# Attention's first steps run among the last groups of the stage before, and the first FFN blocks among its last output projections

## What was changed

Steps -4 to -1 of attention are now called from the loop of the stage before on TensorE, VectorE and ScalarE: of layer 0 with the 8 last key, value and query groups of stage A between their operations, of layer 1 with the 8 W2 blocks of chunk 3 of layer 0 between them; three tables say which group stands at which place. Steps 16 to 19 are gone: their output projections stand behind the first four W1 blocks of chunk 0, and the sums, the statistics and the normalization of chunk 0 for the FFN stand in steps 12 to 15. Scratch is laid out anew so that the buffers of both stages live at once (attention's output of chunk 3, the normalized chunk 0 and its squares share the weight region RQ), PSUM banks are given out accordingly, and in stage A the squares of a chunk stand between the gates of the next. GpSimd issues the W2 loads two per step in steps 0 to 5, three W1 blocks in steps 6 to 8 and two more at step 13 and behind step 15, where it issued the first 14 together ahead of step -4.

```diff
...
@@ -90,8 +90,6 @@
     m.carry = sb(st, "carry", [128, 8], F32)
 
     y = ExitStack()
-    m.Av = sb(y, "Av", [128, 12 * VW])
...
     m.nr = sb(y, "nr", [128, N], F32)
     m.Mx = sb(y, "Mx", [128, 4 * 65], FP16)
     m.mt = [sb(y, f"mt{i}", [128, 8], F32) for i in range(2)]
+    m.Av = sb(y, "Av", [128, 12 * VW])
...
@@ -111,19 +111,21 @@
     y.close()
 
     a = ExitStack()
+    a.enter_context(nc.sbuf_tensor("pad_a", [128, 11556], BF16))
     m.g = sb(a, "gate", [128, 8 * N])
     m.kb = [sb(a, f"kb{i}", [128, N]) for i in range(2)]
     m.kv = [sb(a, f"kv{i}", [128, N], F32) for i in range(2)]
     m.kvs = [sb(a, f"kvs{i}", [128, N], F32) for i in range(2)]
     m.tq = [sb(a, f"tq{i}", [128, N]) for i in range(2)]
-    m.sqa = sb(a, "sqa", [128, 8 * N])
+    m.sqa = m.RO
     a.close()
 
     f = ExitStack()
+    m.SQ = sb(f, "SQ", [128, 8 * N])
     m.HN = sb(f, "HN", [128, 8 * N])
+    m.gl = [sb(f, f"gl{i}", [128, N]) for i in range(2)]
+    f.enter_context(nc.sbuf_tensor("pad_f", [128, 2340], BF16))
     m.HG = sb(f, "HG", [128, NB * N])
-    m.SQ = sb(f, "SQ", [128, 8 * N])
-    m.gl = [sb(f, f"gl{i}", [128, N]) for i in range(2)]
     f.close()
...
         return m.RW[:, o:o + 2048]
 
-    def oT(l, c):
-        return ring(88 * l + 3 + c % 2)
+    RQ3 = m.RQ[:].rearrange("p (j n) -> p j n", j=DJ)
+
+    def oT(l, c, g):
+        if c == 3:
+            return RQ3[:, g, 0:N]
+        return ring(88 * l + 3 + c % 2)[:, N * g:N * (g + 1)]
...
-    def hn(c, j, w=1):
-        t = m.RQ if c == 0 else m.HN
-        return t[:, N * j:N * (j + w)]
+    def hn(c, j):
+        return RQ3[:, j, N:2 * N] if c == 0 else m.HN[:, N * j:N * (j + 1)]
+
+    def hns(c, j0, j1):
+        return RQ3[:, j0:j1, N:2 * N] if c == 0 else by(m.HN[:, N * j0:N * j1], j1 - j0)
+
+    def sq0(j0, j1):
+        return RQ3[:, j0:j1, 2 * N:3 * N]
...
+    PE_WORK = {(-4, "V"): (0, 1), (-3, "V"): (2,), (-2, "SSq"): (3,), (-2, "Rq"): (4,),
+               (-2, "SSk"): (5,), (-2, "Rk"): (6,), (-1, "SSq"): (7,)}
+    VE_WORK = {(-4, "RBq"): (0, 1), (-3, "RBq"): (2,), (-3, "QHq"): (3,), (-2, "RBq"): (4,),
+               (-2, "QHk"): (5,), (-2, "RBk"): (6,), (-2, "m1A"): (7,)}
+    SE_WORK = {(-4, "VE"): (0, 1), (-3, "VE"): (2,), (-2, "LNq"): (3,), (-2, "SQk"): (4,),
+               (-2, "LNk"): (5,), (-1, "SQq"): (6,), (-1, "LNq"): (7,)}
     HEADROWS = ((0, 64), (64, 128))
     PB, SB, RB = (6, 6), (7, 0), (7, 1)
+    WB = (7, 4)
...
-    def pe_stage_a(pe):
+    def pe_stage_a(pe, att):
...
+            if c < 3:
+                groups = ((1, e % 2, ("a_k", n - 1), "p_k"), (2, 2 + e % 2, ("v_kv", n - 1), "p_v"),
+                          (0, 6 + e % 2, ("v_t", n - 1), "p_q"))
             else:
-                pe.wait_ge(s["a_k"], n - 1)
-            for which, b, done, event in ((1, e % 2, None, "p_k"), (2, 2 + e % 2, "v_kv", "p_v"),
-                                          (0, 6 + e % 2, "v_t", "p_q")):
-                if done is not None and n >= 2:
-                    pe.wait_ge(s[done], n - 1)
+                groups = ((1, 2, ("a_k", n), "p_k"), (2, 3, ("v_kv", n), "p_v"),
+                          (0, 4 + e % 2, ("v_t", n - 1), "p_q"))
+                if e == 0:
+                    pe.wait_ge(s["a_mu"], 3)
+                    pe.wait_ge(s["v_va"], 3)
+            for which, b, done, event in groups:
+                if done[1] > 0:
+                    pe.wait_ge(s[done[0]], done[1])
...
-            for e in range(8):
-                qkv(c, e)
+            if c < 3:
+                for e in range(8):
+                    qkv(c, e)
+
+        def meanwhile(i, at):
+            for e in PE_WORK.get((i, at), ()):
+                qkv(3, e)
+
+        for i in range(-4, 0):
+            att.step(i, meanwhile)
...
     def pe_att(pe, l):
         nth = lambda i: 16 * l + i + 1
         odd = lambda i: 12 * l + i - 3
         if l == 0:
-            held = {0: [("a_k", 32)], 1: [("a_k", 32)], 2: [("v_kv", 32)], 3: [("v_kv", 32)],
-                    4: [("a_mu", 3)], 5: [("v_va", 3)], 6: [("v_t", 32)], 7: [("v_t", 32)]}
+            held = {0: [("a_g", 32)], 1: [("a_g", 32)], 2: [("a_k", 32)], 3: [("v_kv", 32)],
+                    4: [("v_t", 32)], 5: [("v_t", 32)], 6: [("v_t", 24)], 7: [("v_t", 24)]}
         else:
-            pe.wait_ge(s["v_x3"], 32)
-            held = {}
+            held = {0: [("v_hg", 88)], 1: [("v_hg", 88)], 2: [("v_hg", 88)], 3: [("v_hg", 88)],
+                    4: [("v_x3", 32)], 5: [("v_x3", 32)], 6: [("v_x3", 24)], 7: [("v_x3", 24)]}
...
+        def ffn_sum_x():
+            take(6, ("a_mu", ln_f(l, 0) + 1))
+            pe.wait_ge(s["v_wa0"], 16 * l + 4)
+            pe.wait_ge(s["v_wa1"], 16 * l + 4)
+            for j in range(DJ):
+                ins = pe.matmul(bank(6), m.ones[:], xts(j, 0), start=(j == 0), stop=(j == 7))
+            ins.then_inc(s["p_sx"], 1)
+
+        def ffn_sum_squares():
+            take(6, ("v_va", ln_f(l, 0) + 1))
+            for j in range(DJ):
+                pe.wait_ge(s["a_fs"], 11 * l + j + 1)
+                ins = pe.matmul(bank(6), m.ones[:], RQ3[:, j, 2 * N:3 * N], start=(j == 0), stop=(j == 7))
+            ins.then_inc(s["p_sum"], 1)
+
+        def extra(i, at):
+            if l == 0 and (i, at) == (0, "SSq"):
                 stage_a_sums()
-            if i == 16:
-                ffn_sums()
+            if (i, at) == (14, "SSq"):
+                ffn_sum_x()
+            if (i, at) == (14, "SSk"):
+                ffn_sum_squares()
+
+        def step(i, meanwhile=extra):
+            if i == -4:
+                pe.wait_ge(s["d_qkvw"], 16 if l == 0 else 144)
+            meanwhile(i, "SSq")
             square_sum(i + 2, 0, 7)
             scores_main(i + 1, 0, 0, 2)
+            meanwhile(i, "V")
             values(i + 4, 0)
             scores_t(i, 1, 1, 7)
             scores_main(i + 1, 0, 1, 3)
             scores_extra(i + 1, 0, 5)
             scores_t(i, 0, 2, 1)
             scores_t(i, 0, 1, 2)
+            meanwhile(i, "Rq")
             rotate(i + 2, 0, 7)
             project(i + 2, 1, 6)
             scores_t(i, 0, 3, 2)
             scores_main(i + 1, 1, 0, 4)
             scores_t(i, 0, 4, 3)
             project_out(i, 0, 7)
+            meanwhile(i, "SSk")
             square_sum(i + 2, 1, 0)
             scores_main(i + 1, 1, 1, 3)
             scores_t(i, 1, 0, 0)
...
+            meanwhile(i, "Rk")
             rotate(i + 2, 1, 1)
             project_out(i, 1, 4)
             project(i + 3, 0, 6)
             attend(i, 1, 5)
...
+        att = Ns()
+        att.step, att.take, att.project_out = step, take, project_out
+        return att
+
+    def pe_ffn(pe, l, att, following):
...
+        def w2_block(c, e):
+            f = 4 * l + c
+            b0 = 4 if l == 0 and c == 3 else 6
+            if e == 0:
+                pe.wait_ge(s["v_hg"], NB * (f + 1))
+            if b0 == 4 and e < 2:
+                pe.wait_ge(s["a_mu"], ln_f(0, 3) + 1)
+                pe.wait_ge(s["v_va"], ln_f(0, 3) + 1)
+            elif 8 * c + e >= 2:
+                pe.wait_ge(s["v_x3"], 8 * f + e - 1)
+            for b in range(NB):
+                ins = pe.matmul(bank(b0 + e % 2), w2(b, e), m.HG[:, N * b:N * (b + 1)],
+                                start=(b == 0), stop=(b == NB - 1))
+            ins.then_inc(s["p_w2"], 1)
+
+        def meanwhile(i, at):
+            for e in PE_WORK.get((i, at), ()):
+                w2_block(3, e)
...
+                if c == 0 and b < 2:
+                    att.take(bb)
+                    att.take(bb + 1)
...
+                if c == 0 and b < 4:
+                    att.project_out(16 + b, 0, WB[0])
+                    att.project_out(16 + b, 1, WB[1])
                 if l == 1 and c > 0 and b == 0:
...
+            if c == 0:
+                att_done(pe, l)
...
+            if l == 0 and c == 3:
+                for i in range(-4, 0):
+                    following.step(i, meanwhile)
+            else:
+                for e in range(8):
+                    w2_block(c, e)
+                    if l == 1 and e >= 2:
+                        sum_z(c, e - 2)
         if l == 1:
...
+        def extra(i, at):
+            if l == 0 and (i, at) == (0, "RBq"):
                 ve_stats(ve, 3)
-            if l == 0 and i == 0:
-                ve_apply_a(ve, 3)
-            if i == 17:
-                ve_stats(ve, ln_f(l, 0))
-            if i == 19:
-                ve_normed(ve, l, 0)
+            if l == 0 and (i, at) == (1, "RBq"):
+                ve_scale_a(ve, 3)
+            if l == 0 and (i, at) == (2, "RBq"):
+                ve_shift_a(ve, 3)
+            if (i, at) == (14, "QHk"):
+                ve_stats(ve, ln_f(l, 0), 6)
+            if (i, at) == (15, "RBq"):
+                ve_norm_scale(ve, l, 0)
+            if (i, at) == (15, "QHk"):
+                ve_norm_shift(ve, l, 0)
+
+        def step(i, meanwhile=extra):
+            meanwhile(i, "RBq")
```

(299 more changed lines are left out.)

120 lines of the change are left out of this document (52 added, 68 removed).

## The computation

```python
# stage A
q, k, v = split(x @ W_qkv.T + b_qkv, 3)
x = _layernorm(x + q * cumsum(k * v, axis=1) * sigmoid(x @ W_gate.T + b_gate))
x1 = x
# two layers; shift_token moves half of the features by one token
for l in range(2):
    q, k, v = split(shift_token(x) @ wqkv[l], 3)          # 8 heads of 64
    q, k = rotary_xpos(l2norm(q) * qs, l2norm(k) * ks)
    o = local_attention(q, k, v)                          # windows of 512, and the one before
    x = x + o @ wo[l]
    h = norm(shift_token(x)) * lg + lb
    a, g = split(h @ w1[l] + b1[l], 2)                    # 2730 hidden
    x = x + (a * gelu(g)) @ w2[l] + b2[l]
out = _layernorm(x1 + x)
```

## The kernel as it stood

| what | value |
|---|---|
| time, median of 3 runs | 1909.81 us (1909.06 to 1910.76) |
| the profiled execution's own time | 1909.51 us |
| its span on the slowest core, core 4 | 1907.7 us |
| spans of the 8 cores | 1900.0 to 1907.7 us |
| TensorE (PE) matmuls busy | 1697.6 us, 89% of the span |
| VectorE (DVE) busy | 862.8 us, 45% |
| ScalarE (ACT) busy | 697.7 us, 37% |
| GpSimd (POOL) busy | 338.2 us, 18% |
| mean granted TensorE clock, core 4 | 0.966 |

### Its profile

How to read it: one execution, slowest core, us unless ns; L and a number is a source line. 1 busy time by engine, 2 the same in 40 slices (tenths; PEclk the granted TensorE clock), 3 DMA queues, 4 the chain that set the end, 5 groups by cost and what they waited for, 6 DMA issues and landing times.

```text
span 1907.7 us, 26853 instructions; the slowest of 8 cores (1900.0 to 1907.7 us)
## 1 busy us (share of the span) xinstructions
PE 1697.6 (89%) x8048; PEld 768.9 (40%) x8208; DVE 862.8 (45%) x1256; ACT 697.7 (37%) x1092; POOL 338.2 (18%) x471
## 2 busy tenths in 40 slices
PE   6999986799876999999999878998679999999995
PEld 2444432344432444444444333444234444444442
DVE  1474455778854231222322167788442343333423
ACT  1223224777762211202111167777512232221311
POOL 7000023333310101101010333333011010010100
PEclk9999997999988999999999999999789999999998
DMA  9930019000002947929474360000069188393841
GB/s 154 167 72 14 9 41 158 12 12 9 5 1 39 154 68 104 165 45 161 79 113 81 66 111 2 12 13 2 1 114 175 18 136 166 62 162 81 149 77 44
DMA packets 49735, 145.68 MB, mean 76 GB/s; under 512 B 5312, under 2 KB 13760, under 8 KB 48832
## 3 DMA queue, kind: packets, MB, share of 16 engines
q0 software_dynamic: 37088, 122.70, 41.3%
q1 hardware_dynamic: 12512, 21.26, 3.6%
HBM read 254.04 MB, written 12.58 MB: 140 GB/s over the span
## 4 chain that ended last, share of the span: by engine, by line
PE 72%; DVE 11%; issue 7%; ACT 4%; DMA 3%; POOL 2%; DVEq 1%; ACTq 0%; POOLq 0%; another core or an unknown queue 0%
PE PS L512 27%; PE PS L532 14%; PE PS L271 6%; PE PS L316 5%; PE PS L342 3%; PE PS L255 3%; DMA RW<-w_i 2%; DVE mt L675 2%; PE PS L413 2%; PE PS L396 2%; POOL kE L1175 2%; PE PS L428 2%; PE PS L362 1%; PE PS L236 1%; PE PS L235 1%
## 5 line engine op out<-in xcount | busy, mean ns | idle before, releaser
L512 PE MATMUL PS<-HN,RW 128*128 128x512 bf16 x1975 | 437.8, 380 | 13.6 <-DVE HG L812 8.5
L812 DVE SCALAR_TENSOR_TENSOR HG<-PS,k_cols,gl 128x512 bf16<-128x512 f32 (+1 forms) x176 | 131.8, 750 | 449.6 <-ACT gl L1037 441.7
L532 PE MATMUL PS<-HG,RW 128*128 128x512 bf16 x1382 | 307.1, 379 | 6.1 <-DVE HG L812 4.1
L512 PEld LDWEIGHTS PS<-HN,RW 128*128 128x128 bf16 x2016 | 197.4, 98 | 252.7 <-issue 19.5
L1037 ACT ACTIVATE gl<-PS,k_cols 128x512 bf16<-128x512 f32 x168 | 115.4, 687 | 415.2 <-PE PS L512 415.0
L1068 POOL DMA_DIRECT2D RW<-w_i x168 | 89.5, 535 | 725.3 <-PE PS L512 670.5
L532 PEld LDWEIGHTS PS<-HG,RW 128*128 128x128 bf16 x1408 | 137.3, 98 | 171.9 <-issue 7.6
L946 ACT ACTIVATE PT<-PS 128x512 bf16<-128x512 f32 (+3 forms) x304 | 158.5, 561 | 89.8 <-PE PS L396 88.0
L271 PE MATMUL PS<-XT,RW 128*128 128x512 bf16 x752 | 165.6, 378 | 1.8 <-ACT gate L880 0.9
L512 PE MATMUL PS<-RQ,RW 128*128 128x512 bf16 x658 | 149.1, 387 | 17.5 <-DVE XT L741 16.5
L833 DVE SCALAR_TENSOR_TENSOR XT<-PS,k_cols,XT 128x512 bf16<-128x512 f32 x64 | 48.0, 751 | 210.6 <-PE PS L532 210.4
(11 more groups left out here) (119 smaller groups left out, 1789.8 us busy)
## 6 DMA issues: line engine op xcount, KB each, us to landing
RW<-w_i POOLq DMA_DIRECT2D x190, 512.0 KB, 10.0
out<-outf SPq DMA_DIRECT2D x32, 256.0 KB, 9.2
RW<-wa POOLq DMA_DIRECT2D x8, 768.0 KB, 41.0
rope<-crope SPq DMA_DIRECT2D x16, 256.0 KB, 2.9
x1h<-XT SPq DMA_DIRECT2D x4, 1024.0 KB, 4.8
x1l<-x1h SPq DMA_DIRECT2D x4, 1024.0 KB, 21.2
XT<-xT POOLq DMA_DIRECT2D x6, 512.0 KB, 64.7
RQ<-wqkv_i POOLq DMA_DIRECT2D x1, 3072.0 KB, 90.3
```

The lines of the kernel that those rows point to most:

```text
L512: ins = pe.matmul(bank(bb + k), w[:, o:o + 128], hn(c, j), start=(j == 0), stop=(j == 7))
L532: ins = pe.matmul(bank(6 + e % 2), w2(b, e), m.HG[:, N * b:N * (b + 1)], start=(b == 0), stop=(b == NB - 1))
L812: ve.scalar_tensor_tensor(m.HG[0:p1, N * b:N * (b + 1)], bank(bb, 0, N, 0, p1), col(lay(l) + 16 + b, 0, p1), m.gl[n % 2][0:p1, :], op0=OP. ...
```

## A guess before measuring

TensorE was taken to bound the kernel almost everywhere except the four seams, where it waits at a lowered clock. Savings 19 + 14 + 34 + 5 = 72 us, less 0 to 5, gave 1838 us, 8 times in 10 between 1815 and 1864.

## On the chip

The kernel now needs 2.6% less time.

The changed kernel takes 1859.89 us (median; 1858.48 to 1861.77) beside 1909.63 us: a ratio of 0.9739, 95% interval 0.9727 to 0.9751, about 50 us less. Forecast were 1838 us, with a range of 1815 to 1864.

The account below looks back on a forecast made before the run.

Parts of the forecast that it names:

- stage A's gates and sums: In stage A, reordered squares should save about 5 of the 7.5 us that the gates wait.
- start, layer 0: At layer 0's attention start, eight stage A groups between the steps recover 60% of 32 us lost: 19 us.
- start, layer 1: At layer 1's attention start, eight groups of the stage before recover 60% of 24 us lost: 14 us.
- the two ends: At attention's ends, W1 starts right behind step 15, normalization and sums waits go, projections run among W1 blocks: 17 us each.
- steps 3 to 13, both layers: Forecast deduction of 0 to 5 us: DMA issues interrupt GpSimd's rotary adds, placed by the forecast in steps 0 to 8.
- The way to end slower: A misplaced group on VectorE or ScalarE holds both stages; 16 groups take 9 us, not 5: about 1930 us; slower 0.04.

## Review

### Why the forecast was right, and where it was too high

The main cause of the 50 us is that TensorE waits less at the four seams between the stages: at the two starts matmuls that depend on nothing there stand between attention's first steps, and at the two ends the first W1 blocks start without the 8.2 us wait for the layer norm, which is computed earlier, while the last projections run among them. With the eight groups put back ahead of attention's first steps, and all else as in the changed kernel, 21 of the 50 us are lost (1879 to 1881 us); with the projections and the layer norm put back behind attention's last step, another 21 (1879 to 1881 us). The remaining 8 are about what stage A gained up to its last chunk, 7.9 us by the traces; neither that part nor the new scratch was run alone.

The forecast had the direction, the place and the mechanism right: 1838 us with a range of 1815 to 1864, and 1859.89 came, 4 us inside the range. The likeliest value was 22 us too low, and its terms were mis-sized as follows (measured by the traces of the slowest cores, net of what came back elsewhere):

| term | forecast, us | measured, us |
|---|---|---|
| stage A's gates and sums | 5 | 7.9 |
| start, layer 0 | 19 | 14.7 less 3.5 in steps 0 to 2 = 11.2 |
| start, layer 1 | 14 | 11.5 |
| the two ends | 34 | 17.5 + 17.3 less 4.7 and 5.3 in the W1 blocks of chunk 0 = 24.8; by the run with the ends put back, 21 |
| steps 3 to 13, both layers | 0 to -5, put down to DMA issues | -1.1 and -3.5 |
| rest of the FFN, both layers | not in the sum | -2.3 and -0.3 |

- **The ends, the step that failed most.** The forecast let "steps 12 to 15 take the squares and the normalization, some of it into slack". TensorE had slack there, but ScalarE's program had an order: the logarithm of the variance stood in front of the exponentials that TensorE needed next, waited 8.25 us for VectorE, and TensorE then waited 5.36 us for the exponentials. Step 14 grew from 18.0 to 26.5 us in layer 0 and from 17.5 to 26.2 in layer 1. With that one logarithm moved behind the exponentials, step 14 took 20.8 and 20.3 us, and the kernel 1849.51 us, 8 us less than the changed kernel by the ratios. By the measured times the two ends are then worth 21 + 8 = 29 us, beside the forecast of 34. In that kernel step 14 took 18.0 us on cores where TensorE's granted clock stayed at 1.00 through it, and 20.3 to 20.8 at 0.83 or 0.84.
- **The starts.** The forecast took 60% of the time that TensorE lost from the start of attention through step 2, 32 us in layer 0 and 24 in layer 1. That was a share of the wrong stretch: only the part up to the row maxima of the first head pair, in step -1, can have filler. In layer 1 that part gained 11.5 us, and between these maxima and those of step 2 nothing changed (43.6 us and 43.7). In layer 0 the latter stretch even grew by 3.5 us (49.6 to 53.1); it now holds the sums and the statistics of stage A's last chunk beside its normalization. In layer 0 the start kept three waits that the filler did not cover: 3.7 us for maxima that stand on VectorE behind the residual of stage A's last chunk, 2.8 us of the first group for a variance whose bank it takes, and 1.8 us for the joined maxima.
- **The gates** were sized too low: all 7.5 us of their waits are gone, as the sigmoids of four groups now stand ahead of the squares.
- **GpSimd's loads.** The forecast took off up to 5 us for loads issued between rotary adds. Steps 3 to 13 grew by 1.1 us in layer 0 and 3.5 in layer 1, but 2.4 of the latter are step 12 alone, in which no load was issued. With the ends put back and the loads left as changed, the same steps took 185.0 and 186.4 us (medians of the eight cores), before the change 185.3 and 185.7. So the issues cost at most 0.7 us there, and most of the growth came with what was moved into steps 12 and 13, the squares of chunk 0.
- **The way to end slower**, groups that take 9 us instead of 5 because each engine runs in order, did not come for the groups. What it named, one engine's order holding another stage, did come at the other end, in step 14.

### What to carry to other kernels

When work is moved into another stage's program, place each piece that waits (here the logarithm that waits for a variance) behind everything of that engine that is already ready; free time on TensorE doesn't pay for a wait on ScalarE in front of TensorE's inputs. A gain from filler is sized by the waits in the stretch where the filler stands, not by a window that reaches beyond it. And work that leaves a seam comes back where it goes: each end shrank by 17 us or more, but its projections took 5 elsewhere, and with the ends put back the kernel lost 21 us in all, not 35.

### What the runs showed of the hardware that had not been expected

TensorE's clock can be lowered with no long wait ahead of it, and on some cores and not on others that run the same step. In step 12 of layer 1 of the changed kernel, TensorE of the slowest core had waits of 0.73 and 1.11 us, and then its clock was lowered for some microseconds; the windows before and in it:

```profile
1262.00:1269.00 7.00, 6.02 (x35) 2.82 (x35) 4.08 (x7) 5.40 (x9) 3.46 (x4) 1.00 0.01 2
1269.00:1276.00 7.00, 5.89 (x29) 3.03 (x29) 5.09 (x10) 4.39 (x10) 1.84 (x2) 0.76 0.00 1
```

TensorE was busy 6.02 and 5.89 of 7 us, yet the granted clock of the second is 0.76, a mean of the 2.4 and 1.2 GHz levels. The step took 19.5 us there; before the change it took 17.2 on every core, at 1.00. Four of the changed kernel's eight cores show the lowered clock and took 19.5 or 19.6 us, the other four kept 1.00 and took 18.0. So some 1.5 us of the longer step go with the clock. The same fall shows on one core of the kernel with the logarithm moved, on all eight with the groups put ahead, and on three with the ends put back. Why it comes on some cores and not on others stayed open. The Trainium skill, in "TensorE: Matmul & The Clock Gate", part 1, describes two levels of which the lower is the resting state and activity brings the higher; the rows agree as to the levels, with 8 attention products in 2.29 us at a granted clock of 0.50 after a wait of 5.36 us, and in 1.25 us at 1.00 after one of 0.34.
